# Source lists of four chunks, destination rows of four steps, a wider spread, and the turned selection on VectorE

### What does this kernel compute?

```python
edge_index = jnp.stack([src, dst])
xn = _layernorm(x, axis=-1)
xw = (xn @ W).reshape(N, 8, 32)
a_src = jnp.einsum('nhc,hc->nh', xw, att_src)
a_dst = jnp.einsum('nhc,hc->nh', xw, att_dst)
e = leaky_relu(a_src[src] + a_dst[dst], 0.2)
m = segment_max(e, dst)
ex = jnp.exp(e - m[dst])
alpha = ex / (segment_sum(ex, dst)[dst] + EPS)
out = segment_sum(xw[src] * alpha[:, :, None], dst)
```

### Which lines change?

The source list is written in another order, so that one fetch brings the indices of four chunks (64 bytes for each partition); for that the write to DRAM goes in pieces of 16 bytes. The destination numbers are fetched for four steps at once. The turned selection becomes one comparison on VectorE with the partition's number. The spread takes the three parts side by side, as 48 columns of one matmul for each tile, and VectorE sums the three in a reduction from PSUM. `y_t` shares the buffers of `q_gram`.

```diff
@@ setup, SyncE
-                for lst, pad, pads in ((src, src_pad, pad_s), (dst, dst_pad, pad_i)):
-                    sp.dma_start(pad[0:full, :], lst[0:full * CHUNK].rearrange("(a b) -> a b", b=CHUNK)).then_inc(scratch_out, 16)
...
+                sp.dma_start(dst_pad[0:full, :], dst[0:full * CHUNK].rearrange("(a b) -> a b", b=CHUNK)).then_inc(scratch_out, 16)
...
+                sp.dma_start(src_lists[:, full:CHUNKS, :], pad_s[:, 0:(CHUNKS - full) * u4].rearrange("p (a u) -> p a u", u=u4)).then_inc(lists_padded, 16)
+                for q in range(4):
+                    lo, hi = q * full // 4, (q + 1) * full // 4
+                    sp.dma_start(src_lists[:, lo:hi, :], src[lo * CHUNK:hi * CHUNK].rearrange("(a p u) -> p a u", p=P, u=u4)).then_inc(scratch_out, 16)
@@ edge stage, GpSimd
-                    pool.wait_ge(idx_in[j], (ch - j) * (16 // R) + 16)
+                    if j == 0:
+                        pool.wait_ge(idx_in[q], (ch - q * R) * (16 // R // 2) + 16)
@@ SyncE
-                def fetch(ch, j):
-                    sp.dma_start(idx[j][:], src_pad[bass.ds(ch, 1), :].rearrange("a (p u) -> (a p) u", u=TC)).then_inc(idx_in[j], 16)
+                def fetch(ch, q):
+                    sp.dma_start(idx[q][:], src_lists[:, bass.ds(ch, R), :]).then_inc(idx_in[q], 16)
@@ ScalarE
-                def load_dst(s, j):
-
-                    act.dma_start(dst_all[j][:], dst_bc[bass.ds(s, 1), :].broadcast_to([P, TC * P])).then_inc(dst_in[j], 16)
-
-                def select_turned(s, j):
-
-                    act.wait_ge(dst_in[j], (s - j) * (16 // R) + 16)
-                    act.activation(apart[j % 2][:], dst_all[j][:], ACT.Square, bias=iota_neg[:])
-                    act.drain()
-                    wait(act, dst_spread, s - R + 1)
-                    act.activation(sel_t[j][:], apart[j % 2][:], ACT.Relu, bias=ones[:, 0:1], scale=-1.0).then_inc(sel_t_ready, 1)
+                def load_dst(s, q):
+
+                    act.dma_start(dst_all[q][:].rearrange("p s e -> p (s e)"),
+                                  dst_bc[bass.ds(s, R), :].rearrange("(a s) e -> a (s e)", a=1).broadcast_to([P, R * TC * P])).then_inc(dst_in[q], 16)
...
-                    load_dst(s + R, j)
-                    select_turned(s + 3, (j + 3) % R)
+                    if j == 1:
+                        act.wait_ge(sel_t_ready, s + 3)
+                        load_dst(s - 1 + 2 * R, k // R % 2)
@@ VectorE
+                def select_turned(s, q, j):
+
+                    if j == 0:
+                        dve.wait_ge(dst_in[q], (s - q * R) * (16 // R // 2) + 16)
+                    wait(dve, dst_spread, s - R + 1)
+                    dve.tensor_scalar(sel_t[j][:], dst_all[q][:, j, :], iota_col[:], None, ALU.is_equal).then_inc(sel_t_ready, 1)
...
+                    dve.wait_ge(dst_spread, s + 1)
+                    dve.tensor_reduce(ends[j % 2][:], p_e(j).rearrange("p (u r a) -> p u a r", u=TC, r=3), AXX, ALU.add)
+                    dve.drain()
                     dve.wait_ge(chunks_in, need)
-                    dve.wait_ge(dst_spread, s + 1)
...
-                    pe3 = p_e(j).rearrange("p (u a) -> p u a", u=TC)
+                    pe3 = ends[j % 2]
...
+                    select_turned(s + 3, (k + 3) // R % 2, (j + 3) % R)
@@ TensorE
-                        for part in range(3):
-                            mm = pe.matmul(p_e(j)[:, u * 2 * H:(u + 1) * 2 * H], sel_t[j][:, u * P:(u + 1) * P],
-                                           adm_parts[:, bass.ds(b, 1), part, :].rearrange("p a f -> p (a f)"), start=(part == 0), stop=(part == 2))
+                        mm = pe.matmul(p_e(j)[:, u * 6 * H:(u + 1) * 6 * H], sel_t[j][:, u * P:(u + 1) * P],
+                                       adm_parts[:, bass.ds(b, 1), :, :].rearrange("p a r f -> p (a r f)"), start=True, stop=True)
```

More of the change, by code:

```diff
@@ L67 @@
 assert STEPS % OCT == 0 and GROUPS_Q * SPAN + OCT < STEPS and OCT % R == 0
-assert CHUNKS * CHUNK >= E and CHUNKS == OCT * (T - 1)
+assert CHUNKS % (2 * R) == 0 and CHUNKS * CHUNK >= E and CHUNKS == OCT * (T - 1)
 def wait(eng, sem, value):
@@ L140, in gps_layer @@
         qn_dram = nc.dram_tensor("qn_dram", (TQ * P, D), F32).ap()
-        src_pad = nc.dram_tensor("src_pad", (CHUNKS, CHUNK), I32).ap()
+        src_lists = nc.dram_tensor("src_lists", (P, CHUNKS, TILES_PER_CHUNK), I32).ap()
         dst_pad = nc.dram_tensor("dst_pad", (CHUNKS, CHUNK), I32).ap()
@@ L150, in gps_layer @@
         ident = sb("ident", [P, P])
-        iota_row = sb("iota_row", [P, P])
+        iota_row = sb("iota_row", [P, NEXP])
         iota_col = sb("iota_col", [P, 1])
-        iota_neg = sb("iota_neg", [P, 1])
         ones = sb("ones", [P, P])
@@ L156, in gps_layer @@
         iota_bf = sb("iota_bf", [P, P], BF16)
-        ident_bf = sb("ident_bf", [P, P], BF16)
         adm_parts = sb("adm_parts", [P, T, 3, 2 * H], BF16)
@@ L230, in gps_layer @@
             scratch_out = sem("scratch_out", c)
+            lists_padded = sem("lists_padded", c)
             ident_ready = sem("ident_ready", c)
@@ L275, in _ @@
                 rest = E - full * CHUNK
-                for lst, pad, pads in ((src, src_pad, pad_s), (dst, dst_pad, pad_i)):
-                    sp.dma_start(pad[0:full, :], lst[0:full * CHUNK].rearrange("(a b) -> a b", b=CHUNK)).then_inc(scratch_out, 16)
-                    sp.dma_start(pad[full:full + 1, 0:rest], lst[full * CHUNK:E].unsqueeze(0)).then_inc(scratch_out, 16)
-                    sp.dma_start(pad[full:full + 1, rest:CHUNK], pads[0:1, 0:CHUNK - rest]).then_inc(scratch_out, 16)
-                    sp.dma_start(pad[full + 1:CHUNKS, :], pads[0:CHUNKS - full - 1, :]).then_inc(scratch_out, 16)
+                sp.dma_start(dst_pad[0:full, :], dst[0:full * CHUNK].rearrange("(a b) -> a b", b=CHUNK)).then_inc(scratch_out, 16)
+                sp.dma_start(dst_pad[full:full + 1, 0:rest], dst[full * CHUNK:E].unsqueeze(0)).then_inc(scratch_out, 16)
+                sp.dma_start(dst_pad[full:full + 1, rest:CHUNK], pad_i[0:1, 0:CHUNK - rest]).then_inc(scratch_out, 16)
+                sp.dma_start(dst_pad[full + 1:CHUNKS, :], pad_i[0:CHUNKS - full - 1, :]).then_inc(scratch_out, 16)
+                u4 = TILES_PER_CHUNK
+                last = rest // u4
+                sp.dma_start(src_lists[:, full:CHUNKS, :], pad_s[:, 0:(CHUNKS - full) * u4].rearrange("p (a u) -> p a u", u=u4)).then_inc(lists_padded, 16)
+                for q in range(4):
+                    lo, hi = q * full // 4, (q + 1) * full // 4
+                    sp.dma_start(src_lists[:, lo:hi, :], src[lo * CHUNK:hi * CHUNK].rearrange("(a p u) -> p a u", p=P, u=u4)).then_inc(scratch_out, 16)
+                sp.wait_ge(lists_padded, 16)
+                sp.dma_start(src_lists[0:last, full:full + 1, :].rearrange("p a u -> p (a u)"),
+                             src[full * CHUNK:E].rearrange("(p u) -> p u", u=u4)).then_inc(scratch_out, 16)
                 sp.dma_start(slot_x[SPARE * SLOT_ROWS:(SPARE + 1) * SLOT_ROWS, :].rearrange("(t p) f -> p t f", p=P),
@@ L284, in _ @@
                     sp.dma_start(qn_dram[t * P:(t + 1) * P, :], zrow[:]).then_inc(scratch_out, 16)
-                sp.wait_ge(scratch_out, (9 + TQ - T) * 16)
+                sp.wait_ge(scratch_out, (10 + TQ - T) * 16)
                 sp.wait_ge(copied, len(turns) + 1)
@@ L317, in _ @@
                 dve.wait_ge(iotas, 1)
-                dve.tensor_copy(iota_row[:], iota_i[:])
+                dve.tensor_copy(iota_row[:], iota_i[:, 0:NEXP])
                 dve.tensor_copy(iota_bf[:], iota_i[:])
                 dve.tensor_copy(iota_col[:], iota_ci[:])
-                dve.tensor_scalar(iota_neg[:], iota_ci[:], -1.0, None, ALU.mult)
                 dve.wait_ge(ident_ready, 1)
-                dve.tensor_copy(ident_bf[:], ident[:])
                 for half in range(2):
@@ L809, in gps_layer @@
         with ExitStack() as c:
-            idx = [sb(f"idx{i}", [P, TC], I32, ctx=c) for i in range(R)]
+            idx = [sb(f"idx{i}", [P, R, TC], I32, ctx=c) for i in range(2)]
             rows_g = sb("rows_g", [P, R, TC, ROW], ctx=c)
             msg = [sb(f"msg{i}", [P, TC, ROW], ctx=c) for i in range(2)]
-            apart = [sb(f"apart{i}", [P, TC * P], BF16, ctx=c) for i in range(2)]
-            dst_all = [sb(f"dst_all{i}", [P, TC * P], BF16, ctx=c) for i in range(R)]
+            dst_all = [sb(f"dst_all{i}", [P, R, TC * P], BF16, ctx=c) for i in range(2)]
             sel = [sb(f"sel{i}", [P, TC, P], ctx=c) for i in range(R)]
@@ L817, in gps_layer @@
             lg = [sb(f"lg{i}", [P, TC, H], ctx=c) for i in range(2)]
+            ends = [sb(f"ends{i}", [P, TC, 2 * H], ctx=c) for i in range(2)]
             qs = sb("qs", [P, GT4, D], ctx=c)
@@ L822, in gps_layer @@
             feat = [sb(f"qfeat{i}", [P, GW], ctx=c) for i in range(FR)]
-            y_t = [sb(f"y_t{i}", [P, GW], ctx=c) for i in range(2)]
+            y_t = q_gram
```

(58 more changed lines are left out.)

### What did one profiled run look like?

One profiled execution on the slowest core, in us unless ns is written; L12 is line 12 of the kernel. 1 busy time (PEld: TensorE's weight loads), 2 busy tenths in 40 slices (PEclk: granted clock), 3 DMA queues, 4 the chain that ended last, 5 costly groups with the idle time before them and its releaser, 6 DMA issues. The chain is left out here.

```text
span 3819.4 us, 65560 instructions
## 1 busy us (share of the span) xinstructions
PE 2859.8 (75%) x15687; PEld 1889.0 (49%) x15688; DVE 2229.5 (58%) x4646; ACT 1270.7 (33%) x2615; POOL 2333.2 (61%) x2161
## 2 busy tenths in 40 slices
PE   4888857989888888888767677767766335999940
PEld 2444423554554545455545454545444324888830
DVE  5899975656666665656555555555555960111148
ACT  2333314554545445454333333333333001222210
POOL 2777746666666666666777777777776582000046
PEclk9999977999999889999777777777777557999975
DMA  4000004444444444444444444544444035777744
GB/s 129 28 31 28 29 25 117 116 114 116 115 115 113 114 111 115 114 111 114 121 122 121 120 122 122 122 122 121 122 122 109 29 128 175 233 232 232 232 128 138
DMA packets 335330, 451.46 MB, mean 118 GB/s; under 512 B 113998, under 2 KB 247660, under 8 KB 335190
## 3 DMA queue, kind: packets, MB, share of 16 engines
q0 software_dynamic: 91088, 256.16, 25.0%
q1 hardware_dynamic: 172806, 128.68, 11.5%
q10 hardware_dynamic: 71328, 65.57, 6.8%
HBM read 395.09 MB, written 56.69 MB: 118 GB/s over the span
## 5 line engine op out<-in xcount | busy, mean ns | idle before, releaser
L920 POOL DMA_INDIRECT rows_g<-node_rows,idx x1568 | 1700.8, 1085 | 687.5 <-issue 467.6
L1142 PE MATMUL p_m<-msg,sel 128*128 128x264 f32 x3520 | 1184.2, 494 | 204.3 <-DVE msg L1112 203.9
L1142 PEld LDWEIGHTS p_m<-msg,sel 128*128 128x128 f32 x3520 | 812.1, 242 | 376.2 <-issue 217.9
L1112 DVE TENSOR_TENSOR msg<-rows_g,msg 128x1024 f32<-128x1024 f32 x440 | 537.7, 1222 | 214.6 <-ACT msg L1015 199.1
L1133 PEld LDWEIGHTS p_sp<-adm_parts,sel_t 128*128 128x128 bf16 x5304 | 209.0, 98 | 417.4 <-issue 396.8
L1037 DVE TENSOR_TENSOR sel<-iota_bf,dst_t 128x512 f32<-128x512 bf16 x441 | 304.6, 691 | 185.9 <-issue 157.8
L1015 ACT ACTIVATE msg<-lg 128x32 f32<-128x32 f32 x440 | 99.7, 227 | 858.8 <-DVE lg L1106 805.0
L964 ACT ACTIVATE apart<-dst_all,iota_neg 128x512 bf16<-128x512 bf16 x443 | 319.3, 721 | 159.3 <-issue 96.5
L1133 PE MATMUL p_sp<-adm_parts,sel_t 128*128 x5304 | 244.1, 172 | 170.8 <-DVE lg L1106 158.5
L980 ACT ACTIVATE qfeat<-p_scr 128x512 f32<-128x512 f32 x442 | 241.4, 597 | 329.7 <-PE p_scr L1159 256.5
L967 ACT ACTIVATE sel_t<-apart,ones 128x512 bf16<-128x512 bf16 x443 | 319.7, 722 | 30.4
(11 more groups left out here) (304 smaller groups left out, 3191.1 us busy)
## 6 DMA issues: line engine op xcount, KB each, us to landing
dst_all<-dst_bc ACTq DMA_DIRECT2D x444, 128.0 KB
wa<-in_L_ffn_w_dram SPq DMA_DIRECT2D x64, 512.0 KB, 3.9
wb<-in_L_ffn_w_dram SPq DMA_DIRECT2D x64, 512.0 KB, 5.1
rows_g<-node_rows,idx POOLq DMA_INDIRECT x1568
xs<-slot_x SPq DMA_DIRECT2D x64, 256.0 KB, 3.2
slot_y<-ysb POOLq DMA_DIRECT2D x64, 256.0 KB, 4.4
bb<-in_L_ffn_b_dram SPq DMA_DIRECT2D x64, 128.0 KB, 5.1
qs<-qn_dram ACTq DMA_DIRECT2D x14, 512.0 KB, 4.4
```

The source lines that it names most:

```text
L920: pool.indirect_dma_start(rows_g[:, j, u, :], None, node_rows, bass.IndirectOffsetOnAxis(ap=idx[j][:, u:u + 1], axis=0)).then_inc(gathered ...
L1112: dve.tensor_tensor(m4, g3[:, :, 0:D].rearrange("p u (h e) -> p u h e", h=H), msg[j % 2][:, :, D:ROW].unsqueeze(3).broadcast_to([P, TC, H, ...
L1142: mm = pe.matmul(p_m[j % 2][:, 0:ROW], sel[j][:, u, :], msg[j % 2][:, u, :], start=(u == 0), stop=(u == TC - 1))
```

### How long did it take before?

| | before |
|---|---|
| median of three runs, us | 3,815.87 (3,806.33 to 3,823.05) |
| profiled execution: time, us | 3,821.04 |
| profiled execution: span, us | 3,819.4 |
| mean granted TensorE clock, share of full | 0.828 |
| TensorE matmul busy, us (share) | 2,859.8 (75%) |
| GpSimd busy, us (share) | 2,333.2 (61%) |
| VectorE busy, us (share) | 2,229.5 (58%) |
| ScalarE busy, us (share) | 1,270.7 (33%) |

### What did the forecast say?

The prediction took TensorE to bound the edge stage's half with queries and GpSimd the other. Its terms, 62 + 10 - 12 - 10 - 35, gave 15 us less: 3,800 us, between 3,735 and 3,880.

### Faster or slower?

The edit cost 3.6% of the run time.

The changed kernel takes 3,951.3 us (median of eight runs, 3,947.2 to 3,961.8) against 3,814.9 us for the kernel before (median of eight): ratio 1.0363, 95% interval 1.0347 to 1.0379, so slower by 3.6%, or 136 us. The profiled execution took 3,946.7 us at a span of 3,944.8.

The account below looks back on a forecast made before the run.

Parts of the forecast that it names:

- The write was estimated at 35 us: Setup: writing the source list in 49,920 pieces of 16 bytes, while every other engine is done, costs 35 us.
- The prediction's way to slower: Setup: list pieces cost in proportion to the bias columns' wait, 151 us, giving 3,905 us; slower had chance 0.31.
- The half with queries was to gain 60 us: Edge stage, 208 steps with queries: 62 us gained by the spread, 10 by ScalarE, 12 lost on VectorE.
- 62 from the spread: Query half, TensorE: four spread matmuls for twelve take a third of the time, 0.3 us less a step.
- 10 from ScalarE: Query half: ScalarE loses 1.44 us of work a step but mostly waits for TensorE, so 10 us gained.
- 12 lost on VectorE: Query half: added reduction and comparison, at most 0.69 us each, on the path in steps with reciprocals; about 12 us lost.
- TensorE sets the pace there: Query half: TensorE idles little, and GpSimd loses 174.6 us of 1,000 waiting for message multiplies.
- the nearly free move to VectorE: Edge stage: VectorE's added reduction and comparison lose about 12 us with queries and 10 us in the other half.
- The other half was to lose 10 us: Edge stage without queries: VectorE has 1.57 us a step to spare, but its added work may stretch the gather; 10 us lost.
- GpSimd sets the pace there: Half without queries: 786.4 us of gathers and 214.9 us of their issue fill the 1,000 us.
- Fewer list fetches: Fetching the lists less often shortens nothing that is waited for; no gain was counted.

### Why was the prediction wrong: the price of a list written in 16-byte pieces?

The main cause of the slowdown is the write of the source list from DRAM to DRAM in 49,920 pieces of 16 bytes. It holds SyncE's queue for 203.5 us of the program's first block, while from 43 us on all other engines wait, and the edge stage starts 202.2 us later. With the list written in rows of 2 KB as before, and the rest of the change kept, the kernel took 3,741.9 us instead of 3,951.3, 1.7% below the kernel before.

1. *The write was estimated at 35 us; it cost 202.* This is the term that was mis-sized, and it alone turned the sign. The estimate rested on 2,048 pieces of 16 bytes of the bias columns, waited for 6.2 us, of which the prediction called most a fixed latency. The trace bears that reading out: the records of the pieces take up 1.5 us of the wait, 0.7 ns each, and 24 times 1.5 us is 36. The step that failed is to carry this price over to the list. The bias columns go from SBUF to DRAM, the list from DRAM to DRAM, and there a piece took 4.1 ns. The prediction's way to slower, 24 times the whole wait or 151 us, gave 3,905 us and came nearer, but by luck: by the same records its price of 3 ns a piece was latency for the most part. Nothing runs beside the write, so every microsecond of it counts whole. From DRAM to DRAM the price of a piece also depends on its length: in a kernel that wrote as many bytes in pieces of 32, in another order, the write took 20.9 us. Issued from two queues, the pieces of 16 bytes held up the edge stage by only 20.9 us less, so the pace of one queue is not the limit. The transfer engines were not busy all the time either: a share of 0.19 in the 80 us from 75 us on, against 1.03 to 1.08 with pieces of 32 bytes. Neither end was slow alone in these traces: the bias columns are short writes to DRAM, and with the list written as before a fetch, 512 pieces of 16 bytes read from DRAM into SBUF, moved in 0.73 us (median of 96, from the packets of the trace), though those pieces lie side by side and the write's are read 2 KB apart. What holds up pieces of 16 bytes from DRAM to DRAM stays open. The Trainium skill's page "DMA: Bandwidth & Descriptors" (section Specifications) asks for at least 512 bytes in a transfer for the full rate and says that below it the engine reads, modifies and writes. The traces agree in the direction, 4 GB/s in pieces of 16 bytes and 44 to 48 in pieces of 32.

2. *The half with queries was to gain 60 us (62 from the spread, 10 from ScalarE, 12 lost on VectorE); it gained 35.1.* This half is the first 208 of 440 steps, in which the queries of the linear attention are worked off too. That TensorE sets the pace there was right at first: it is busy 898 us of 1,000 before, and 854 after the change. Taken in order, from one trace each: the grouped fetches alone (indices of four chunks in one transfer, destination numbers of four steps in another) gained 5.7 us; the wide spread on top, 54.7; then the selection moved to VectorE lost 16.5; the new order of the list lost another 8.8, which may be no more than the difference between two traces. The spread itself saves 0.18 us a step, not 0.3: four matmuls of 48 columns take 0.27 us, three fifths of the twelve's 0.46. That is 38 us over 208 steps. A saving of about the same size, which the prediction did not have, goes with it: each of the eight matmuls of a step that sum the messages takes 424 ns against 448 (415 with the list as before, 421 with the selection on ScalarE besides, 443 to 448 wherever the twelve matmuls stay), 40 us over 208 steps. TensorE did not turn all of both into time, as its lower busy share shows. The mean granted clock of TensorE was 0.93 of full against 0.91 in these 1,000 us; how much of the shorter matmuls is the clock's was not separated. ScalarE's two activations of 0.72 us a step turned into waiting, for TensorE (215.7 to 293.3 us of 1,000) and more for VectorE's logits (152.2 to 309.9). The step that failed besides is the nearly free move to VectorE. The comparison takes 346 ns and the reduction 350, half of the bound of 0.69 us each, but VectorE runs its instructions in one line, and both stand in it: beside the wide spread, the selection on VectorE cost 37 us of the whole (3,741.9 against 3,705.1 us), beside the twelve matmuls nothing that is clear of the noise (3,785.5 against 3,794.2). Which later instruction suffers most was not isolated.

3. *The other half was to lose 10 us; it gained 41.1.* That GpSimd sets the pace there was right: its gathers of source rows and their issue fill 1,000 of 1,000 us before and after. The predicted loss is there: the selection on VectorE lengthened this half by 12.9 us, the gather from 1,049 to 1,066 ns (17 ns on some 825 gathers are 14 us). The direction was wrong, because the prediction put the rest of the change at nothing here: grouped fetches alone gained 23.9 us, and the wide spread on top of them 28.8 with the selection on ScalarE. The prediction took the gather's length for a matter of how much work VectorE has. It is a matter of what VectorE is doing when a gather starts. Sorted by that, from the timelines of 1,000 us each (1,900 to 2,900 before, 1,850 to 2,850 in the others, of which the last ends its gathers at 2,834), with the time above the 947 ns of an undisturbed gather (the median of all gathers in the kernel before):

| gathers that start during | before: number, us above in all | list as before, rest changed | that, selection on ScalarE |
|---|---|---|---|
| the message multiply (two inputs in SBUF) | 199, 113.7 | 207, 78.5 | 206, 68.2 |
| the selection `sel` (two inputs in SBUF) | 50, 5.5 | 103, 9.3 | 25, 5.4 |
| any other instruction, or none | 456, 0.1 | 420, 0.2 | 497, 0.2 |

Once a step, a gather starts inside the multiply and is held about until it ends. An instance in the kernel before and one in the changed kernel (timeline):

```profile
2302.30 1.23 DVE L1112 TENSOR_TENSOR msg<-rows_g,msg 128x1024 f32<-128x1024 f32 x1
...
2302.72 1.62 POOL L920 DMA_INDIRECT rows_g<-node_rows,idx  x1 [0.30 <-issue]
```

```profile
2507.54 0.94 POOL L926 DMA_INDIRECT rows_g<-node_rows,idx  x1 [0.30 <-issue]
2507.76 1.23 DVE L1127 TENSOR_TENSOR msg<-rows_g,msg 128x1024 f32<-128x1024 f32 x1
2508.79 1.01 POOL L926 DMA_INDIRECT rows_g<-node_rows,idx  x1 [0.30 <-issue]
```

In the first the multiply has 0.81 us to go when the gather starts, and the gather takes 0.67 us longer than 0.95; in the second 0.20 us are left, and it takes 0.06 longer; the gather that had begun before the multiply is not held at all. The changed kernel starts its multiply earlier in the round of a gather, so less of it is left when the next one begins: 0.52 us on the mean, against 0.70 before. The gain follows: some 825 gathers in that half (705 in 1,000 us, over 1,169.6 us), each 51 ns shorter (1,115 to 1,064), are 42 us; the stage gained 41.1. With the grouped fetches alone the gather took 1,087 ns, 28 less, which is 23 of the 23.9 us that they gained. Why they and the spread shift the multiply against the gathers was not isolated. The Trainium skill's page "SBUF — State Buffer" (section Who interferes with whom) says that a VectorE instruction with two inputs in SBUF contends with a GpSimd instruction that reads SBUF, and that the order of issue decides which of the two is blocked. The instances above agree, the gather that began first included. The same section's inference that such a multiply does not hold back the making of descriptors does not hold for these gathers.

4. *Fewer list fetches were to shorten nothing that is waited for.* Of the layout of the list this was right: with its indices fetched in 512 pieces of 16 bytes from rows of 2 KB, the edge stage was as short (2,270 us from first to last gather, against 2,278). Grouping the fetches of indices and of destination numbers did gain, 0.5% of the whole by itself (3,794.2 us, ratio 0.9946, interval 0.9930 to 0.9963); which of the two groupings gained was not separated.

The sum with the measured sizes: 202.2 - 35.1 - 41.1 = 126 us more between the two profiled executions.

### What carries over to other kernels?

A price read off a row of the profile holds for that row's source and destination: pieces of 16 bytes cost 0.7 ns each from SBUF to DRAM and 4.1 from DRAM to DRAM. Look at the shortest contiguous run of a transfer that rearranges data in DRAM, and do not take the price of a run as constant: doubling it from 16 to 32 bytes cut the same 800 KB from 203 us to 21. Where a cheaper fetch needs a new layout, put the price of making the layout beside the gain of the fetch first, above all when it is made in a stage where nothing runs beside it; here the old layout, read in short pieces inside the busy stage, cost nothing. And where GpSimd's gathers set the pace, look at what VectorE is doing when each one starts, not at VectorE's share of busy time.

### What was not expected of the hardware?

- Writing a list from DRAM to DRAM in pieces of 16 bytes ran at 4 GB/s (4.1 ns a piece); in pieces of 32 bytes at 44 to 48 GB/s (0.84 ns a piece, with the wait for the landing).
- Pieces of 16 bytes from SBUF to DRAM ran at 22 GB/s (2,048 in 1.5 us, 0.7 ns a piece) in the same kernel.
- A second issuing queue made the 16-byte write only about a tenth faster (first gather at 772.1 us against 793.0).
- A gather that starts inside a VectorE multiply of two inputs in SBUF was held until about 0.13 us before the multiply's end: 0.57 us on the mean of 199 gathers that had 0.70 us of the multiply before them. One that was already running was not held, nor was one that started during VectorE's reduction from PSUM (102 of them in the kernel with the list written as before).
- The parts of the change did not add up: the wide spread was worth 89 us with the selection on ScalarE and 44 us with it on VectorE.
